# Words' norm applied as factors behind the first layer of a token tower

## The edit

Gain and centring move ahead of the first layer, the root behind it. `center`, the matrix I - 1/128, is now made by VectorE and is no longer part of the constants that are loaded. TensorE multiplies `htab` by it, VectorE scales that by the gain into `lnT`, and the first layer runs on it. The roots are spread over all partitions by a product with the identity, copied to `factors`, and multiply the first layer's output in `g1` ahead of GELU. The norm's bias goes through the first layer as one column and joins GELU's bias. The fill products inside the stage are gone, table rows 2 and 3 of the words move between the halves of the second layer, and repeated waits on semaphores (`again`) are dropped in one place (11 become 1) and put in at four others (4 on ScalarE, 5, 6 and 5 on VectorE). Four semaphores of the first half's expert weights become two with counts.

```diff
--- before.py
+++ after.py
@@ -64,8 +64,8 @@
 S_TB, S_COL, S_SLOPE, S_SCOL, S_DIFF, S_NEGC, S_END = 0, 15, 23, 31, 32, 168, 296
 R_EMB, R_POS, R_ID, R_END = 0, 64, 72, 200
 
-C_CEN, C_CAUS, C_II, C_BLK, C_LEAST, C_FEW, C_PICK, C_END = (
-    0, 128, 256, 320, 384, 448, 452, 484)
+C_CAUS, C_II, C_BLK, C_LEAST, C_FEW, C_PICK, C_END = (
+    0, 128, 192, 256, 320, 324, 356)
 
 W_Q, W_K, W_V, W_KC, W_QC, W_P, W_R, W_END = 0, 256, 512, 576, 640, 704, 768, 776
 W_CEN, W_SEL, W_COL, W_ALL = 776, 904, 936, 940
@@ -117,7 +117,7 @@
         sm = sb("sm", [P, S_END])
         words_sb = sb("words_sb", [P, R_END])
         ident = words_sb[:, R_ID:R_ID + P]
-        center = cst[:, C_CEN:C_CEN + P]
+        center = sb("center", [P, P])[:, :]
         tb = sm[:, S_TB:S_TB + B_END]
         slope_bc = sm[:, S_SLOPE:S_SLOPE + H]
         slope_col = sm[0:D, S_SCOL:S_SCOL + 1]
@@ -151,12 +151,14 @@
         onehot = sb("onehot", [P, POS, NCHUNK], F16)
         htab = sb("htab", [P, 4, DT])
         xt = sb("xt", [P, 4, DT])
+        word_bias = sb("word_bias", [P, 2])
         lnT = sb("lnT", [P, 4 * P])
         g1 = sb("g1", [P, 2, 4 * P])
         locb2 = sb("locb2", [P, 2])
         locd = sb("locd", [P, POS, 2, VOCAB])
         locdb = sb("locdb", [P, POS, 2, VOCAB])
         top_p = sb("top_p", [P, POS, DT], F16)
+        factors = top_p[:, :, :].rearrange("p c n -> p (c n)").bitcast(F32)
         table_p = sb("table_p", [P, POS, DT], F16)
         top_l = sb("top_l", [P, POS, TAB], F16)
         table_l = sb("table_l", [P, POS, TAB], F16)
@@ -258,7 +260,9 @@
 
         def weights_loaded(h, pr):
 
-            return (s("m_loaded1"), pr + 1) if h == 1 else (s(f"m_loaded0{pr}"), 1)
+            if h == 0:
+                return (s("m_copied"), 1) if pr == 2 else (s("m_loaded0"), (1, 2, 0, 3)[pr])
+            return s("m_loaded1"), pr + 1
 
         def few_before(r, d):
 
@@ -296,6 +300,9 @@
 
         def local_bank(k):
             return (3, 5)[k]
+
+        def factor_bank(g):
+            return 6 + g
 
         def word_row(k):
             return PS[:, (7, 2)[k // 2], k % 2 * DT:(k % 2 + 1) * DT]
@@ -430,25 +437,42 @@
             for k in range(4):
                 pe.wait_ge(s("htab_ready"), k // 2 + 1)
                 nc.tensor.transpose(word_row(k), htab[:, k, :], ident).then_inc(s("word_rows"), 1)
-            keep_warm(6, 6, 512, True)
-
+            pe.wait_ge(s("center_ready"), 1)
+            for g in range(2):
+                mm(PS[:, 4 * g, 0:256], center, htab[:, 2 * g:2 * g + 2, :].rearrange("p k n -> p (k n)")
+                   ).then_inc(s("centred_words"), 1)
             table_rows_of_words(0)
             table_rows_of_words(1)
-            keep_warm(6, 1, 512, True)
-
-            for k in range(4):
-                pe.wait_ge(s("xt_ready"), k + 1)
-                nc.tensor.transpose(PS[:, 4 * (k // 2), k % 2 * P:(k % 2 + 1) * P], xt[:, k, :], ident).then_inc(s("xtT"), 1)
-                if k >= 2:
-                    table_rows_of_words(k)
-
-            pe.wait_ge(s("ld_mlp"), 16)
-            for k in range(2):
+
+            def word_factors(g):
+
+                pe.wait_ge(s("rstd_t"), g + 1)
+                for k in range(2):
+                    i = mm(PS[:, factor_bank(g), k * P:(k + 1) * P],
+                           rstd["t"][:, 2 * g + k:2 * g + k + 1].broadcast_to([P, P]), ident)
+                i.then_inc(s("factor_mm"), 1)
+
+            def words_first_layer(k):
+
                 pe.wait_ge(s("lnT_ready"), k + 1)
                 for f in range(2):
                     mm(PS[:, mlp_bank(f, k), 0:256], tw[:, T_L1 + f * P:T_L1 + (f + 1) * P], lnT[:, k * 256:(k + 1) * 256]
                        ).then_inc(s("mlp1"), 1)
+
+            pe.wait_ge(s("ld_small"), 16)
+            pe.wait_ge(s("ld_mlp"), 16)
+            for f in range(2):
+                i = mm(PS[:, local_bank(0), 256 + f:257 + f], tw[:, T_L1 + f * P:T_L1 + (f + 1) * P], tb[:, B_LB:B_LB + 1],
+                       start=False)
+            i.then_inc(s("word_bias_mm"), 1)
+            word_factors(0)
+            words_first_layer(0)
+            word_factors(1)
+            words_first_layer(1)
             for k in range(2):
+                if k == 1:
+                    table_rows_of_words(2)
+                    table_rows_of_words(3)
                 for f in range(2):
                     pe.wait_ge(s("g1_ready"), 2 * k + f + 1)
                     i = mm(PS[:, local_bank(k), 0:256], tw[:, T_L2 + f * P:T_L2 + (f + 1) * P],
@@ -947,11 +971,12 @@
             i.then_inc(s("decay_raw"), 1)
             a(dec[:, :], sm[0:D, S_NEGC:S_NEGC + CH], ACT.Exp, scale=slope_col).then_inc(s("decay_raw"), 1)
             a(table_use[:, 1:2], eps_col[:, 0:1], ACT.Gelu)
+            act.wait_ge(s("factor_ready"), 2)
             for k in range(2):
                 for f in range(2):
-                    act.wait_ge(s("mlp1"), 2 * k + f + 1)
-                    a(g1[:, f, k * 256:(k + 1) * 256], PS[:, mlp_bank(f, k), 0:256], ACT.Gelu,
-                      bias=tb[:, B_L1 + f:B_L1 + f + 1]).then_inc(s("g1_ready"), 1)
+                    act.wait_ge(s("scaled"), 2 * k + f + 1)
+                    a(g1[:, f, k * 256:(k + 1) * 256], g1[:, f, k * 256:(k + 1) * 256], ACT.Gelu,
+                      bias=word_bias[:, f:f + 1]).then_inc(s("g1_ready"), 1)
             act.wait_ge(s("locb_ready"), 1)
             for k in range(2):
                 act.wait_ge(s("mlp2"), k + 1)
@@ -966,7 +991,7 @@
             act.wait_ge(s("small_mm"), 1)
             a(rt[:, DT:TAB], PS[:, B_SMALL, 0:D]).then_inc(s("rt_ready"), 1)
             a(w2u[:, :], PS[:, B_SMALL, 256:256 + P], scale=1.0 / LAGS).then_inc(s("small_read"), 1)
-            again("locb_ready", 2, 11)
+            act.wait_ge(s("locb_ready"), 2)
             act.wait_ge(s("summ"), 1)
             a(hT[:, :], PS[:, B_SELF, 256:256 + NCHUNK], bias=pool_b, scale=1.0 / (POS * ST)
               ).then_inc(s("h_ready"), 1)
@@ -1127,6 +1152,7 @@
             a_squares(0, range(C2))
             a(take_high[:, :], ident, ACT.Copy, scale=sm[:, S_COL + 2:S_COL + 3]).then_inc(s("take_high_ready"), 1)
             a_squares(1, (0,))
+            again("t_r", 4, 4)
             a_high(0, 0)
             a_squares(1, (1,))
             a_high(0, 1)
@@ -1212,6 +1238,23 @@
 
             table_words(0)
             table_words(1)
+            v.tensor_scalar(center, ident, -1.0 / DT, None, ALU.add).then_inc(s("center_ready"), 1)
+
+            def words_gain(k):
+                dve.wait_ge(s("centred_words"), k + 1)
+                v.tensor_scalar(lnT[:, k * 256:(k + 1) * 256], PS[:, 4 * k, 0:256], tb[:, B_LG:B_LG + 1], None, ALU.mult
+                                ).then_inc(s("lnT_ready"), 1)
+
+            def factors_copy(g):
+                dve.wait_ge(s("factor_mm"), g + 1)
+                v.tensor_copy(factors[:, 256 * g:256 * g + 256], PS[:, factor_bank(g), 0:256]).then_inc(s("factor_ready"), 1)
+
+            def words_scaled(k, f):
+                dve.wait_ge(s("factor_ready"), 2 * k + 1)
+                dve.wait_ge(s("mlp1"), 2 * k + f + 1)
+                cols = slice(k * 256, (k + 1) * 256)
+                tt(g1[:, f, cols], PS[:, mlp_bank(f, k), 0:256], factors[:, cols], ALU.mult).then_inc(s("scaled"), 1)
+
             dve.wait_ge(s("word_rows"), 2)
             stats_sums("t", table_rows, PAIRS[0])
             dve.wait_ge(s("word_rows"), 4)
@@ -1222,23 +1265,24 @@
             stats_eps("t", PAIRS[0])
             stats_merge("t", PAIRS[1])
             stats_eps("t", PAIRS[1])
-            for k in range(4):
-                dve.wait_ge(s("rstd_t"), k // 2 + 1)
-                v.tensor_scalar(xt[:, k, :], word_row(k), mv["t"][:, k, 0:1], rstd["t"][:, k:k + 1],
-                                ALU.subtract, ALU.mult).then_inc(s("xt_ready"), 1)
-
-
             dve.wait_ge(s("ld_small"), 16)
-            for k in range(2):
-                dve.wait_ge(s("xtT"), 2 * k + 2)
-                v.tensor_scalar(lnT[:, k * 256:(k + 1) * 256], PS[:, 4 * k, 0:256], tb[:, B_LG:B_LG + 1],
-                                tb[:, B_LB:B_LB + 1], ALU.mult, ALU.add).then_inc(s("lnT_ready"), 1)
+            words_gain(0)
+            words_gain(1)
+            factors_copy(0)
+            dve.wait_ge(s("word_bias_mm"), 1)
+            tt(word_bias[:, :], PS[:, local_bank(0), 256:258], tb[:, B_L1:B_L1 + 2], ALU.add).then_inc(s("factor_ready"), 1)
+            words_scaled(0, 0)
+            words_scaled(0, 1)
+            factors_copy(1)
+            words_scaled(1, 0)
+            words_scaled(1, 1)
             v.tensor_scalar(locb2[:, 0:1], tb[:, B_L2:B_L2 + 1], ST, None, ALU.mult).then_inc(s("locb_ready"), 1)
             tt(pool_b, tb[:, B_PB:B_PB + 1], tb[:, B_MB:B_MB + 1], ALU.subtract).then_inc(s("locb_ready"), 1)
             ch.step(v.tensor_copy(fb_bc[:, :], tb[:, B_FB:B_FB + 1].broadcast_to([P, P])))
             dve.wait_ge(s("ld_tow"), 16)
```

(5 more changed lines are left out.)

## What the kernel has to compute

```python
# word stage: h = emb[chunks] + pos; there are only 64 tokens x 8 positions, so 512 different rows
def _ln(x, g, b):
    mu = jnp.mean(x, axis=-1, keepdims=True)
    var = jnp.mean((x - mu) ** 2, axis=-1, keepdims=True)
    return (x - mu) * jax.lax.rsqrt(var + EPS) * g + b
h = emb[chunks] + pos[None, None, :, :]
local = h + _mlp2(_ln(h, lln_g, lln_b), lw1, lb1, lw2, lb2)      # 128 -> 256 -> 128, exact GELU
summ = local.mean(axis=2) @ pool_w + pool_b                      # one state for 8 tokens
# 3 rounds of messages between the states of a row, then logits = _ln(local + bc) @ head_w
h = logits
h = h + attention(layernorm(h))                                  # 8 heads, decaying linear attention
h = h + ffn(layernorm(h))                                        # a shared and 8 private experts, the best 2
```

## Baseline

| | before |
| --- | --- |
| median of 3 runs | 108.05 us (107.99 to 108.16) |
| the profiled execution, its own time | 107.98 us |
| its span in the profile, slowest core | 106.4 us (all cores 106.3 to 106.4) |
| granted TensorE clock, share of full, by core | 0.995 to 1.0 |
| TensorE busy | 98.1 us, 92% of the span |
| VectorE busy | 76.2 us, 72% |
| ScalarE busy | 67.2 us, 63% |
| GpSimd busy | 33.1 us, 31% |
| products in the chain that ended last | 78% of the span for all of TensorE, 74% for those of line 409 |

### Its profile

The page is one execution under the profiler, slowest core; times in us unless marked ns, Lnnn a source line. Parts: engine busy times, 40 slices in busy tenths (PEclk is TensorE's granted clock), DMA queues, the critical chain, the costliest instruction groups (busy, mean ns, idle before and its releaser), DMA issues.

```text
span 106.4 us, 3094 instructions; the slowest of 8 cores (106.3 to 106.4 us)
## 1 busy us (share of the span) xinstructions
PE 98.1 (92%) x930; PEld 58.6 (55%) x930; DVE 76.2 (72%) x255; ACT 67.2 (63%) x165; POOL 33.1 (31%) x44
## 2 busy tenths in 40 slices
PE   2999999999987997998999989999999999999980
PEld 1448798978865843445765543654444343355440
DVE  1279446938969979899998879975796884325851
ACT  4294894757859767794167877606668566758600
POOL 6542520020030252555618004520500021714540
PEclk9999999999999999999999999999999999999999
DMA  1898499910000000000000000000000000000011
GB/s 40 134 254 290 117 254 218 236 50 0 0 0 0 6 0 3 0 9 0 0 6 3 0 3 0 6 0 6 0 0 0 0 0 6 6 0 6 0 49 49
DMA packets 1760, 4.67 MB, mean 44 GB/s; under 512 B 208, under 2 KB 976, under 8 KB 1616
## 3 DMA queue, kind: packets, MB, share of 16 engines
q1 hardware_dynamic: 1744, 4.47, 16.6%
HBM read 4.21 MB, written 0.26 MB: 42 GB/s over the span
## 4 chain that ended last, share of the span: by engine, by line
PE 78%; issue 6%; DVE 6%; POOL 3%; ACT 3%; POOLq 1%; DVEq 0%; ACTq 0%
PE PS L409 74%; POOL rstd_u L1673 2%; DVE probs L1456 1%; PE PS L765 1%; POOLq L109 1%; POOL yacc L1731 1%; DVE g L1326 1%; ACT square L932 1%; PE PS L432 1%; DVE h_res L1394 1%; DVE ytmp L1568 1%; ACT gring L932 1%; ACT pre L932 1%; PE PS L441 1%; DVE idle L1203 0%
## 5 line engine op out<-in xcount | busy, mean ns | idle before, releaser
L932 ACT ACTIVATE gring<-PS,late 128x512 f32<-128x512 f32 x36 | 23.1, 684 | 9.9 <-PE PS L409 9.9
L409 PE MATMUL PS<-gring,late 128*64 128x512 f32 x72 | 18.7, 598 | 0.0
L409 PE MATMUL PS<-idle 128*128 128x512 f16 (+1 forms) x47 | 13.3, 416 | 1.9 <-DVE idle L1203 1.9
L409 PE MATMUL PS<-xs,w_hi 128*64 128x512 f16 x72 | 14.3, 384 | 0.3 <-ACT gring L932 0.2
L409 PE MATMUL PS<-xs,w_lo 128*64 128x512 f16 x72 | 14.1, 379 | 0.0
L1673 POOL TENSOR_TENSOR rstd_u<-ve_u,minus_half 128x1 f32<-128x1 f32 x4 | 3.0, 757 | 20.9 <-ACT square L932 20.9
L409 PEld LDWEIGHTS PS<-xs,w_hi 128*64 128x64 f16 x72 | 4.6, 108 | 8.6 <-issue 7.3
L409 PEld LDWEIGHTS PS<-idle 128*128 128x128 f16 x47 | 4.9, 111 | 6.5 <-issue 4.5
L1549 DVE COPY mb<-PS 128x512 f32<-128x512 f32 x7 | 4.7, 685 | 5.1 <-PE PS L409 5.1
L1721 POOL TENSOR_TENSOR probs<-probs,decays 128x512 f32<-128x512 f32 x4 | 5.2, 1294 | 9.5 <-ACT probs L932 9.5
L1456 DVE TENSOR_TENSOR probs<-PS,decays 128x512 f32<-128x512 f32 x12 | 7.7, 678 | 0.5 <-PE PS L409 0.5
(11 more groups left out here) (236 smaller groups left out, 233.9 us busy)
## 6 DMA issues: line engine op xcount, KB each, us to landing
w_raw<-in_w SPq DMA_DIRECT2D x2, 576.0 KB, 8.2
late<-in_w SPq DMA_DIRECT2D x1, 619.5 KB, 11.6
tw<-in_towerw SPq DMA_DIRECT2D x1, 608.0 KB, 6.6
ids_sb<-in_ids SPq DMA_DIRECT2D x1, 512.0 KB, 7.6
wa<-in_attnw SPq DMA_DIRECT2D x1, 470.0 KB, 4.9
tw<-in_towerw SPq DMA_DIRECT2D x1, 256.0 KB, 4.8
cst<-in_consts SPq DMA_DIRECT2D x1, 242.0 KB, 6.8
sm<-in_small SPq DMA_DIRECT2D x1, 148.0 KB, 3.3
```

The source lines that it names most:

```text
L409: return nc.tensor.matmul(o, lhsT, rhs, start=start, stop=stop, skip_group_check=True)
L932: return nc.scalar.activation(o, i, f, **kw)
```

## A guess before measuring

The word stage was taken to be bound by TensorE once its inputs are there; pooling 0.6 us earlier, with dropped and added waits counting for little, gave 108.05 - 0.6 = 107.45 us, range 106.95 to 108.05.

## Measured

Change in run time: -0.68%.

The changed kernel takes 107.38 us (median of 4 runs, 107.26 to 107.46) where the kernel before took 108.09 us beside it (107.99 to 108.16). The ratio is 0.9932 with a 95% interval of 0.9920 to 0.9944, so it is faster by 0.7 us. Some executions fall into a slower state, in which cores of one die show a lower granted clock and the time is some 10 us longer; every time and ratio here is of the others. The profiled execution took 107.36 us; its spans by core are 105.3 to 105.8 us, where they were 106.3 to 106.4.

The account below looks back on a forecast made before the run.

Parts of the forecast that it names:

- Pooling starts at about 12.85 and not 13.46: End of the word stage: with less work between root and first layer, TensorE's pooling products start at 12.85 us, before 13.46.
- the 7.6 us at which the factors were to start: Word stage on TensorE: the products behind the first root, factors first, were to run from about 7.6 us.
- The 5.2 us of products behind the root: TensorE, word stage: factors 0.45 twice, first layer 0.97 twice, second layer 0.95 twice, table rows 0.45, in all 5.2 us.
- the time of the fill products: Word stage before the root: centring was to use the time in which TensorE ran idle fill products.
- 0.6 us should pass through: Behind pooling: the order is as before, so the 0.6 us won there should reach the kernel's end, 108.05 to 107.45.
- Dropping ten repeated waits gives little, since TensorE's other products end just before that state is used: Ahead of the first state's copy: ten waits gone, 0.33 us idle there, were to bring little.
- Twenty repeated waits cost at most 0.03 each, mostly in slack: Waits put in later in the kernel: at most 0.03 us each, mostly where the engine has slack.
- VectorE close but not binding: Word stage: VectorE's work about 3.9 us, done at 11.1, GELU until 11.65; the last second-layer product needs it at 12.3.
- The strongest way to a loss: Later waits on the chain, 0.6 us in all, and VectorE delaying the second layer 0.3 us: 108.35 us; chance of slower 0.10.

## Afterwards

### Why the prediction came out, and which steps of it did not hold

The forecast was 107.45 us and the measured time is 107.38. The direction is right, and that the total came out is luck: on the slowest core the word stage gave 0.45 us less than forecast, and ten dropped waits and a pause that moved, which the forecast put at nothing, gave 0.45 us.

**The change of the word stage does not carry the gain by itself.** The prediction gave it all 0.6 us. On the slowest cores of the two traced executions it gave 0.15 us; the ten waits dropped ahead of the first state's copy gave 0.19, and a pause of ScalarE that no longer falls on a GELU of the experts gave 0.26. The main cause of the measured gain is thus a pair, of which the word stage is the smaller part here: a shorter word stage, and streams of instructions laid so that none of the engines' pauses, one every 128 instructions, falls on the chain. With the word stage changed and every repeated wait left as it had been, the kernel took 108.39 us, 0.3% more than the kernel before (interval 0.14 to 0.46%): the pause on the GELU was gone there as well, but two others, gaps of 0.35 and 0.41 us, stood on the chain and cost more than that and the word stage had won. With ten of the eleven waits gone as well it took 107.88 us, and with twenty other waits put in 107.38. The reverse shows it too: in the kernel before, with its word stage as it was, one wait fewer of the eleven took the time to 107.71 us, 0.39% less (0.24 to 0.54%), which is over half of what the whole change won (0.68%).

**"Pooling starts at about 12.85 and not 13.46": the mis-sized term is the 7.6 us at which the factors were to start.** On the slowest core pooling started at 13.11. The 5.2 us of products behind the root took 4.88 (8.23 to 13.11), less than summed. But the factors started at 8.23 and not 7.6. The two centring products ran at half rate, 1.71 us from their start to the next product where another core took 0.87, and the two bias products, 0.36 us, stand ahead of the factors and in no term of the forecast; where the centring ran at full rate both fitted in ahead of the root, and the factors started at 7.68. The kernel before had fill products in that place, and how long they took mattered less: six of them took 1.46 us on one core and 2.36 on another, and pooling started at 13.34 and 13.46 (at 13.62 in another execution, where they took 2.51); in the changed kernel it started between 12.54 and 13.11. The prediction took the time of the fill products as free without asking at what rate real products would run there. With the bias products left out, a core of this kind started pooling at 12.80; the kernel took 107.31 us all the same, since VectorE's stream, one instruction shorter, then had a pause on the chain.

**"0.6 us should pass through": 0.15 passed.** Of the 0.35 us won at the start of pooling on the slowest core, 0.2 were lost within it, since the second copy of `locd` is now what the fifth pooling product waits for.

**"Dropping ten repeated waits gives little, since TensorE's other products end just before that state is used": wrong, and wrong twice.** The step read the busy time of the last product (0.57 us from 17.33) as the time until the next can start. Products are pipelined: with one wait in place of the eleven, and nothing else changed, the next product followed 0.40 us behind, and the state's products started 0.26 us earlier. Of that 0.07 us reached the second state's square, as ScalarE then paused ahead of a GELU and VectorE was held by another pass. And the kernel before with that one edit took 107.82 us, 0.25% less (0.15 to 0.35%), mainly through something that the step did not look for: the pause at the other end of the kernel, 0.26 us, that the removed instructions had placed on a GELU. Taking one wait of the eleven away was enough, 107.71 us.

**"Twenty repeated waits cost at most 0.03 each, mostly in slack": the slack held, the bound and the sign of the whole did not.** A met wait takes ScalarE 0.055 to 0.06 us where nothing hides it; the bound, 0.33 us of idle time over eleven waits, left out those that ran beside the copy before them. And the twenty are worth 0.5 us by the medians (107.88 to 107.38), of which the traces show 0.38: they move VectorE's pause from between two met waits, on the chain, to the last of four passes in a row.

**VectorE close but not binding held.** On the slowest core the second layer's products, with the table rows between them, follow each other without a gap from 10.93 to 13.11 us. The forecast for the last scaling, 11.1 us, and for GELU, 11.65, measured 11.70 and 12.37, late by 0.6 and 0.7 us, as the factors were by 0.6. The product that needs the last GELU started at about 12.7 us and not 12.3, so both engines stayed ahead of TensorE.

The strongest way to a loss was put down to new waits on the chain, 108.35 us. A loss of that size was there, 108.39 us, in the word stage alone, but by the opposite: without those waits.

The pauses stand 128 instructions apart, ahead of 60, 188, 316 and 444 of VectorE's stream and of 60, 188 and 316 of ScalarE's. Behind passes in a row, or ahead of a wait that is still open, they cost nothing; right behind a met wait they show as gaps of 0.32 to 0.41 us. The Trainium skill, "Runtime: NRT & Kernel Launch", section "Instruction fetch mechanics", says that an engine's instruction memory is refilled in blocks of 16 KiB, 256 instructions each, and that crossing a boundary is mostly hidden.

### What to carry to other kernels

When idle fill work ahead of a root, a transfer or a table load is replaced by work that is needed, price it at the lower clock and on the worst core, since a program of eight cores ends with its last. When a change adds or drops instructions on any engine, waits too, look on every engine for gaps of 0.3 us that no release explains, at the same distances in its stream of instructions (here 128), and compare kernels only where these fall on the same kind of place: here they were larger than the effect under study and reversed its sign. In front of an instruction that follows its last wait directly, a few harmless waits in an earlier idle stretch can move such a gap off the chain.

### What had not been expected of the hardware

- One instruction fewer on ScalarE, a wait that is met, takes 0.4 us off the whole kernel, and one more leaves the time as it was though it moves a pause from one end of the kernel to the other: 107.71, 108.15 and 108.21 us with ten, eleven and twelve of them.
- ScalarE and VectorE pause at the same numbers of their streams, every 128 instructions, and 8 KB of instructions are fetched as they pass most of them.
- A met wait costs ScalarE 0.055 to 0.06 us of its own where nothing hides it, by the spacing of the eleven waits in the chain and by the 0.06 us that the state's products won when one was taken away.
- The granted clock reads 1.00 in the first 8 us on all cores, while the same products take 0.87 us on one core and 1.71 on another.
- The array of small constants landed between 3.7 and 5.9 us on different cores and executions. Once TensorE's part of the word stage was short enough, that alone set a core's pooling back by 0.3 us.
